# Where the softmax denominators, the filler and the value products stand within a half segment of attention

### What is the reference?

```python
mod = (_silu(L0_c) @ L0_wmod).reshape(L0_c.shape[0], 6, 1, -1)
sa, ca, ga, sb, cb, gb = (mod[:, i] for i in range(6))
ga = (2 * (ga >= 0) - 1) * jnp.maximum(jnp.abs(ga), 0.25)
gb = (2 * (gb >= 0) - 1) * jnp.maximum(jnp.abs(gb), 0.25)
h = _layernorm(x) * (1 + ca) + sa
x = x + ga * attn(h)       # layernorm, q k v, softmax(q k^T / 8) v, Wo
h = _layernorm(x) * (1 + cb) + sb
x = x + gb * ffn(h)        # x_dq = round(h * 127 / max|h|) rescaled;  x_dq @ ternary.T + bias
```

### Which lines change?

On TensorE the denominators of half segment `h` move from round 0 of `h + 1` to the end of round 3 of `h`, behind a wait for the last exponential of `h`. The filler of position 0 is split over rounds 0 and 1 (4 of 8 products each; it was whole in round 1), the filler of position 1 is whole in round 2 (it was split over 2 and 3), and rounds 2 and 3 hold 4 and 2 pairs of value products (3 and 3). The order of the units in bank 7 becomes position 0, position 1, denominators.

On VectorE the denominators come ahead of the segment's output, the reciprocals are parted from `normalise`, and normalising comes after the evacuation of position 1. The sums of the modulation come in pairs in every second half segment (8 of them per part, as before), and the ternary weights in pairs in half segments 45, 47, 57 and 59 (one in each of 42 to 49 before), with two buffers for their transposes.

```diff
-    tern = sb("tern", [128, D], BF16, 202)
+    terns = [sb("tern0", [128, D], BF16, 202), sb("tern1", [128, D], BF16, 138)]
...
-    for h in range(65):
-        for pos in (-1, 0, 1):
-            u = ("D", h - 1, 0) if pos < 0 else (FX, FY)[pos].get(h)
-            if u and u[1] >= 0:
+    for h in range(64):
+        for pos, u in ((0, FX.get(h)), (1, FY.get(h)), (2, ("D", h, 0))):
+            if u:
                 IDX[(h, pos)] = len(PLACE)
                 PLACE[u] = (h, pos)
...
-    PARTW = {w + kc: (n, kc, j) for n, (_, w, j) in enumerate(PART) for kc in range(8)}
+    MODS = {w + kc: (8 * n + kc - 1, 8 * n + kc)
+            for n, (_, w, j) in enumerate(PART) for kc in (1, 3, 5, 7)}
...
-                if h + 2 in PARTW:
-                    n, kc, _ = PARTW[h + 2]
-                    mod_load(PART[n][0], kc, 8 * n + kc)
+                for n in MODS.get(h + 2, ()):
+                    mod_load(PART[n // 8][0], n % 8, n)
...
+            def reciprocals():
+
+                v.drain()
+                for q in (0, 32, 64, 96):
+                    v.tensor_copy(dsw[q:q + 32, :], dsum[q ^ 32:(q ^ 32) + 32, :])
+                v.drain()
+                v.tensor_tensor(dsw[:, :], dsum[:, :], dsw[:, :], ALU.add)
+                v.drain()
+                v.reciprocal(ru[:, :], dsw[:, :])
+                v.drain()
+                v.tensor_copy(rt[:, 1, :].rearrange("p (b c) -> p b c", c=32),
+                              ru[:, :].unsqueeze(2).broadcast_to([128, 16, 32]))
...
             def normalise(n):
                 p, qb = seg(n)
-                v.drain()
-                for q in (0, 32, 64, 96):
-                    v.tensor_copy(dsw[q:q + 32, :], dsum[q ^ 32:(q ^ 32) + 32, :])
-                v.drain()
-                v.tensor_tensor(dsw[:, :], dsum[:, :], dsw[:, :], ALU.add)
-                v.drain()
-                v.reciprocal(ru[:, :], dsw[:, :])
-                v.drain()
-                v.tensor_copy(rt[:, 1, :].rearrange("p (b c) -> p b c", c=32),
-                              ru[:, :].unsqueeze(2).broadcast_to([128, 16, 32]))
                 v.drain()
                 v.transpose(rt[:, 0, :], rt[:, 1, :])
...
                 if i == 0:
                     v.wait_ge(d_pk, 32)
                 else:
-                    v.wait_ge(d_tt, 16 * i)
+                    v.wait_ge(s_tn, i)
...
+                if i >= 2:
+                    v.wait_ge(d_tt[i % 2], 16 * (i // 2))
+                v.tensor_scalar(terns[i % 2][:, :], enc[:, :], 1.0, gbc[:, o:o + 1],
...
+                if h >= 1:
+                    denominators(h - 1)
                 if h >= 2 and h % 2 == 0:
                     head_out(h // 2 - 1)
-                if h >= 1:
-                    denominators(h - 1)
                 if h in NGAP:
                     norm_out(h)
                 evacuate(h, 0)
                 if h >= 2 and h % 2 == 0:
+                    reciprocals()
+                for n in MODS.get(h, ()):
+                    mod_sum(n % 8, n, PART[n // 8][2])
+                evacuate(h, 1)
+                if h >= 2 and h % 2 == 0:
                     normalise(h // 2 - 1)
-                if h in PARTW:
-                    n, kc, j = PARTW[h]
-                    mod_sum(kc, 8 * n + kc, j)
-                if 42 <= h < 50:
-                    ternary(h - 42)
+                if h in (45, 47, 57, 59):
+                    i = 2 * (45, 47, 57, 59).index(h)
+                    ternary(i)
+                    ternary(i + 1)
...
-                evacuate(h, 1)
+            denominators(63)
             head_out(31)
-            denominators(63)
+            reciprocals()
             normalise(31)
...
                     else:
                         pv(8 * h - 2)
                         pv(8 * h - 1)
-                        dn(h - 1)
+                    fill(h, 0, range(0, 4))
                 elif b == 1:
                     norm(h)
-                    fill(h, 0, range(0, 8))
+                    fill(h, 0, range(4, 8))
                 elif b == 2:
...
-                    for s in range(8 * h, 8 * h + 3):
+                    for s in range(8 * h, 8 * h + 4):
                         pv(s)
-                    fill(h, 1, range(0, 4))
+                    fill(h, 1, range(0, 8))
                 else:
-                    fill(h, 1, range(4, 8))
-                    for s in range(8 * h + 3, 8 * h + 6):
+                    for s in range(8 * h + 4, 8 * h + 6):
                         pv(s)
-            t.wait_ge(s_exp, NS)
+                    t.wait_ge(s_exp, 8 * h + 8)
+                    dn(h)
             pv(NS - 2)
             pv(NS - 1)
-            dn(63)
```

More of the change, by code:

```diff
@@ L170, in build_nc @@
     d_m = [sem(f"d_m{i}") for i in range(2)]
-    d_pk, d_tt = sem("d_pk"), sem("d_tt")
+    d_pk = sem("d_pk")
+    d_tt = [sem(f"d_tt{i}") for i in range(2)]
     d_wo = [sem(f"d_wo{i}") for i in range(4)]
@@ L271, in _ @@
                 sy.wait_ge(s_tn, i + 1)
-                sy.dma_start_transpose(wtf[:, :, o * 128:(o + 1) * 128], tern[:, :]
-                                       ).then_inc(d_tt, 16)
+                sy.dma_start_transpose(wtf[:, :, o * 128:(o + 1) * 128],
+                                       terns[i % 2][:, :]
+                                       ).then_inc(d_tt[i % 2], 16)
             for i in range(4):
@@ L634, in denominators @@
                     v.tensor_tensor(dsum[:, :], dsum[:, :], rt[:, 0, 0:512:32], ALU.add)
-            def normalise(n):
-                p, qb = seg(n)
+            def reciprocals():
                 v.drain()
@@ L647, in normalise @@
                               ru[:, :].unsqueeze(2).broadcast_to([128, 16, 32]))
+            def normalise(n):
+                p, qb = seg(n)
                 v.drain()
@@ L718, in ternary @@
                 v.drain()
-                v.tensor_scalar(tern[:, :], enc[:, :], 1.0, gbc[:, o:o + 1],
+                if i >= 2:
+                    v.wait_ge(d_tt[i % 2], 16 * (i // 2))
+                v.tensor_scalar(terns[i % 2][:, :], enc[:, :], 1.0, gbc[:, o:o + 1],
                                 ALU.subtract, ALU.mult).then_inc(s_tn, 1)
@@ L1008, in _ @@
                         t.wait_ge(s_fe, len(PLACE))
-                        t.wait_ge(d_tt, 128)
+                        t.wait_ge(d_tt[0], 64)
+                        t.wait_ge(d_tt[1], 64)
                     if i >= 2:
```

### What does the profiler show before the change?

One profiled execution on the slowest core, in us unless ns is written; L12 is line 12 of the kernel. 1 busy time (PEld: TensorE's weight loads), 2 busy tenths in 40 slices (PEclk: granted clock), 3 DMA queues, 4 the chain that ended last, 5 costly groups with the idle time before them and its releaser, 6 DMA issues.

```text
span 890.1 us, 14823 instructions; the slowest of 8 cores (881.4 to 890.1 us)
## 1 busy us (share of the span) xinstructions
PE 706.4 (79%) x4576; PEld 244.7 (27%) x4576; DVE 551.4 (62%) x1222; ACT 653.2 (73%) x726; POOL 112.4 (13%) x156
## 2 busy tenths in 40 slices
PE   0940998999999888888879787887887767879877
PEld 0410433323333222222223222222222222324332
DVE  5187734455456456666666666666664466788885
ACT  1034874998989999989977897797999893554452
POOL 1030001000000111101110111001000011223331
PEclk9975999999999999999989999999999999989999
DMA  8999251020020114124132114232210233355534
GB/s 225 313 254 147 54 72 25 5 20 2 1 25 2 48 29 91 48 73 83 61 119 25 49 48 84 25 84 60 60 49 1 96 100 114 104 145 154 161 101 166
DMA packets 77581, 73.84 MB, mean 83 GB/s; under 512 B 61760, under 2 KB 63808, under 8 KB 77504
## 3 DMA queue, kind: packets, MB, share of 16 engines
q1 hardware_dynamic: 51344, 39.86, 17.0%
q0 software_dynamic: 26160, 33.04, 16.2%
HBM read 60.31 MB, written 8.39 MB: 77 GB/s over the span
## 4 chain that ended last, share of the span: by engine, by line
PE 42%; DVE 21%; ACT 15%; issue 10%; DMA 6%; DVEq 3%; SPq 1%; ACTq 1%; POOL 1%; POOLq 0%
PE PS L925 11%; ACT pr L461 11%; PE PS L863 10%; PE PS L881 6%; PE PS L870 5%; DMA x2T<-yr 3%; DVE rt L629 3%; PE PS L807 2%; DVE x L761 2%; DVE hr L791 2%; DVE hr L794 2%; ACT jkb L469 2%; DMA wst<-wmod 2%; PE PS L1014 2%; PE PS L831 1%
## 5 line engine op out<-in xcount | busy, mean ns | idle before, releaser
L461 ACT ACTIVATE pr<-PS,negB 128x1024 bf16<-128x1024 f32 x512 | 524.6, 1130 | 68.7 <-PE PS L865 64.7
L863 PE MATMUL PS<-q_st,k_st 64*128 64x512 bf16 x512 | 154.7, 382 | 56.1 <-ACT pr L461 54.3
L865 PE MATMUL PS<-q_st,k_st 64*128 64x512 bf16 x512 | 156.4, 386 | 0.0
L870 PE MATMUL PS<-pr,vv 128*64 128x512 bf16 x512 | 148.2, 392 | 0.6 <-ACT pr L461 0.6
L872 PE MATMUL PS<-pr,vv 128*64 128x512 bf16 x512 | 148.3, 392 | 0.0
L863 PEld LDWEIGHTS PS<-q_st,k_st 64*128 64x128 bf16 x512 | 30.5, 93 | 165.8 <-issue 165.8
L881 PE MATMUL PS<-pr,onesb 128*32 128x512 bf16 x1024 | 68.3, 387 | 9.3 <-DVE vv L688 3.9
L1014 PE MATMUL PS<-wtf,qT 128*128 128x512 bf16 x256 | 61.5, 398 | 17.1 <-DVE x L768 17.1
L925 PE MATMUL PS<-x2T,wk 128*128 128x512 bf16 x224 | 57.3, 402 | 13.7 <-DVE rt L629 13.0
L870 PEld LDWEIGHTS PS<-pr,vv 128*64 128x64 bf16 x512 | 40.8, 109 | 96.4 <-issue 83.5
L998 PE MATMUL PS<-wop,attn 128*128 128x512 bf16 x256 | 59.1, 386 | 7.3 <-DVE x L761 7.3
(11 more groups left out here) (138 smaller groups left out, 945.0 us busy)
## 6 DMA issues: line engine op xcount, KB each, us to landing
wst<-wmod POOLq DMA_DIRECT2D x32, 512.0 KB, 3.9
wst<-wmod SPq DMA_DIRECT2D x16, 512.0 KB, 19.3
xr<-x SPq DMA_DIRECT2D x16, 512.0 KB, 4.4
out<-x SPq DMA_DIRECT2D x16, 512.0 KB, 3.9
xt<-x SPq DMA_DIRECT2D x8, 512.0 KB, 13.0
xt<-x POOLq DMA_DIRECT2D x8, 512.0 KB, 9.9
wos<-wo POOLq DMA_DIRECT2D x8, 512.0 KB, 4.9
wq<-wq POOLq DMA_DIRECT2D x8, 256.0 KB, 5.6
```

Source lines behind the costliest of these rows:

```text
L461: a.activation(pr(s)[:, :], bank2(2 * (s % 3)), AF.Exp, bias=negB[:, c:c + 1], scale=0.125).then_inc(s_exp, 1)
L863: t.matmul(PS[:, b, :], k_st[0:64, p % 2, e], q_st[0:64, p % 2, c], start=True, stop=True)
L865: t.matmul(PS[:, b + 1, :], k_st[64:128, p % 2, e], q_st[64:128, p % 2, c], start=True, stop=True, tile_position=(64, 0)).then_inc(s_qk, 1)
L870: t.matmul(PS[0:64, 6, :], vvs[p // 4][:, j, 2 * (p % 4), :], pr(s)[:, 0:512], start=(j == 0), stop=(j == 15))
```

### How fast was the old version?

| | before |
|---|---|
| median of 3 runs | 893.21 us (891.3, 893.21, 911.32) |
| the profiled execution, its own time | 891.74 us |
| span of its slowest core (8 cores: 881.4 to 890.1) | 890.1 us |
| TensorE busy | 706.4 us (79%) |
| ScalarE busy | 653.2 us (73%) |
| VectorE busy | 551.4 us (62%) |
| first exponential starts / last one ends | 149.6 / about 739.5 us |
| the 512 exponentials: busy, idle before them until TensorE's scores | 524.6 us, 64.7 us |
| mean granted TensorE clock of the core, share of full speed | 0.957 |

### Did it help?

Change in run time: +1.2%.

The kernel became slower, not faster. It takes 903.87 us (median of 4 runs, 901.88 to 906.56) against 893.71 us before; the ratio is 1.0125 with a 95% interval from 1.0079 to 1.017. One of the four runs before, of 911.32 us, was in a slower state of the chip: it counts in the median of 893.71 us and not in the ratio.

A forecast was written before the change was run, and what follows sets the result against it. ScalarE's exponentials were taken to pace attention, with a 0.61 us wait for scores per half segment. Savings of 14 + 5 + 1 less 1 us lost gave 19 us: predicted 874 us, range 861 to 888.

The forecast's parts named there:

- TensorE was the limit of the regular gap, and the change balances its rounds: Attention: rounds 0 and 1 take 4.9 us against 4.1 us of exponentials; rebalancing removes most of ScalarE's 0.61 us wait.
- VectorE would keep 0.2 to 0.3 us per half segment, and 14 us would be saved: Attention: 0.2 to 0.3 us of the wait stays; about 0.4 us saved in some 34 half segments, 14 us.
- 5 us saved in the stage of the value filler (half segments 0 to 15): First sixteen half segments: value filler whole in round 2, its evacuation holding the denominators; 0.3 us saved each, 5 us.
- 1 us lost by the work in pairs: Stage of gates, sums and ternary weights: VectorE's work in pairs, 2.6 us or more at once, loses 1 us on balance.
- 1 us from denominators that start earlier at the end: End of attention: the last denominators start earlier, saving 1 us.
- The strongest way to the other side: In attention, VectorE's paired work holds transposes some 3 us and waiting denominators stall TensorE; about 898 us; slower given 0.06.

### Why was the prediction wrong?

**The main cause.** The kernel takes 903.9 us, where 893.7 us were measured before and 874 us forecast. The change made TensorE need VectorE's transposed denominators 2.3 us earlier, while VectorE delivers them only 1.4 us earlier. In most odd half segments from 16 on the filler now waits 1.41 us for them, and ScalarE 1.33 to 1.45 us, where ScalarE had waited 0.61 to 0.72 us in nearly every half segment, odd and even. That eats all that the better balance of TensorE's rounds gave, and where VectorE has a little more to do, it costs more than it gave. Two runs show it. With TensorE's program untouched and only the normalising of a segment (1.47 us of VectorE) moved behind that transpose, the kernel took 865.6 us instead of 903.9 us. With VectorE's program untouched and only the filler moved back out of round 0 into round 1, it took 873.0 us. The granted clock is not behind the regular gap: around a wait of 1.41 us it was 1.00 (405.0 to 408.0 us and 408.4 to 411.4 us). The two places where the gaps grew most are told below: half segments 16 to 31, by 3.8 us, and 56 to 63, by 5.6 us.

**TensorE was the limit of the regular gap, and the change balances its rounds: right.** The forecast read the gap of 0.61 us per half segment from rounds 0 and 1, whose 4.9 us stood against 4.1 us of exponentials. After the change the even half segments have no gap at all. With the later normalising alone put into the kernel before, its 0.61 us stayed to the hundredth, and with the later normalising in the kernel after the regular gap is 0.00 us. In half segments 16 to 31 that is 10.5 against 1.2 us. These two kernels differ in VectorE's order too, so that this is the gain of the whole change there and not of TensorE's rounds alone.

**VectorE would keep 0.2 to 0.3 us per half segment, and 14 us would be saved: this step failed.** It kept 1.33 us in each second one, 0.67 us on average, which is what was there before (0.61 to 0.72 us), so the 14 us did not come. The forecast saw the right wait: the filler waited already 0.56 us for the transpose, and 8 us of work lay ahead of it. But it took the new wait to be about as long as the old one. Counted from the scores of round 0 of an even half segment, on rows of one pair in either trace:

| | before | after |
|---|---|---|
| TensorE could start the filler of the odd half segment | 414.93 - 403.50 = 11.43 us | 424.60 - 415.43 = 9.17 us |
| VectorE let it start | 415.49 - 403.50 = 11.99 us | 426.01 - 415.43 = 10.58 us |
| wait | 0.56 us | 1.41 us |

The first line is the second less the wait. The rows of the pair before; the filler of the odd half segment follows the last of them at 415.49:

```profile
403.50 0.37 PE L863 MATMUL PS<-q_st,k_st 64*128 64x512 bf16 x1 [0.53 <-ACT pr L461]
...
406.67 0.69 DVE L601 TENSOR_REDUCE nrm<-PS 128x1 f32<-128x512 f32 x1
...
413.18 1.28 DVE L662 SCALAR_TENSOR_TENSOR macc<-wst,sc,macc 128x1024 f32<-128x1024 f32 x1
...
414.52 0.72 DVE L629 STREAM_TRANSPOSE rt<-PS 128x512 f32<-128x512 f32 x1
```

The rows of the pair after:

```profile
415.43 0.39 PE L873 MATMUL PS<-q_st,k_st 64*128 64x512 bf16 x1
...
426.01 1.02 PE L935 MATMUL PS<-x2T,wq 128*128 128x512 bf16 x4 [1.41 <-DVE rt L630]
```

VectorE's timeline after, in that pair, shows why the second line could not follow the first:

```profile
418.54 0.69 DVE L602 TENSOR_REDUCE nrm<-PS 128x1 f32<-128x512 f32 x1 [1.15 <-PE PS L948]
...
420.22 0.69 DVE L688 CAST k_st<-PS 128x512 bf16<-128x512 f32 x1
...
421.53 0.70 DVE L641 COPY dsw<-dsum 32x16 f32<-32x16 f32 x4
...
423.39 0.71 DVE L653 STREAM_TRANSPOSE rt<-rt 128x512 f32<-128x512 f32 x1
424.17 0.69 DVE L655 TENSOR_TENSOR attn<-ot,rt 128x512 bf16<-128x512 f32 x1
425.04 0.72 DVE L630 STREAM_TRANSPOSE rt<-PS 128x512 f32<-128x512 f32 x1 [0.17 <-DVE attn L655]
```

VectorE idles 1.15 us until TensorE's norm product of round 1, which still comes 3.1 us behind round 0. From there to the transpose of the denominators lie 6.50 us of work with hardly a break, against 7.85 us before (406.67 to 414.52); what it shed is one sum of 1.28 us. The work did not start earlier either: its first operation waits for TensorE's round 1.

The Trainium skill's page "TensorE: Matmul & The Clock Gate", section "Architectural detail: the array is 16× 32×32, not 1× 128×128", calls VectorE's queue a strict FIFO. The trace agrees: the transpose that TensorE needs, ready since 405.93, stood behind two operations that nobody was waiting for until 407.56.

**The granted clock fell behind the longest of these waits: missing from the sum.** Ahead of the transpose that half segment 17 needs (and 25, 41 and 49) VectorE evaluates two guards instead of one and waits 0.88 us for GpSimd between them. The filler then waits 2.53 us. The kernel after:

```profile
317.60 1.50 PE L935 MATMUL PS<-x2T,wk 128*128 128x512 bf16 x4 [2.53 <-DVE rt L630]
319.03 0.60 PE L873 MATMUL PS<-q_st,k_st 64*128 64x512 bf16 x1
```

and its windows (columns: us, then busy time of TensorE, its weight loads, VectorE, ScalarE and GpSimd, then the granted clock, DMA share, GB/s):

```profile
312.00:317.00 5.00, 3.06 (x32) 0.77 (x28) 4.22 (x12) 4.69 (x5) 1.99 (x4) 1.00 0.44 136
317.60:320.60 3.00, 3.00 (x10) 0.75 (x11) 0.11 (x1) 0.75 (x1) 0.00 (x0) 0.57 0.10 38
```

The granted clock was 1.00 and, after the idle 2.53 us, 0.57 over the next 3 us: mostly at 1.2 GHz, the lower of its two levels. Four filler products took 1.50 us instead of 1.02 us, and the scores behind them 0.60 instead of 0.39 us each, so ScalarE waited 3.15 us. In the median of the cores half segments 16 and 17 together went from 1.3 to 3.7 us of gaps, and 24 and 25 from 1.8 to 3.2 us, which is nearly all of the 3.8 us that 16 to 31 lost. With the normalising moved, half segments 17 and 25 kept 0.53 and 0.44 us. At the lower clock the products of 512 columns start 0.42 to 0.43 us apart (698.08, 698.50 and 698.93 in the trace after), and at the full one 0.21 to 0.24 us apart (419.89, 420.13, 420.34 and 420.56). The same page of the Trainium skill, section "Wait — 56ns, not 53.3ns?", gives 426.7 ns and 215.7 ns for back-to-back products of that size, and the trace agrees with both to 0.03 us.

**5 us saved in the stage of the value filler (half segments 0 to 15): wrong, 0.9 us more idle there.** The forecast let the order of the evacuations cost something, but not enough. Even with the later normalising the half segments 0 to 15 keep 13.3 us of gaps in the new order, against 11.2 us in the old one, so here the new order costs a little by itself. The trace after shows where: the value filler is evacuated at 221.05 only, behind the reciprocals (219.35 to 221.14), and the denominators wait for it, as the forecast had it.

```profile
221.05 0.41 DVE L692 CAST vv<-PS 128x256 bf16<-128x256 f32 x1
...
221.61 1.05 PE L891 MATMUL PS<-pr,onesb 128*32 128x512 bf16 x16 [0.61 <-DVE vv L692]
```

ScalarE's gap behind this is 0.63 us (223.14), and it stays at 0.63 us with the normalising moved. No run changed this place alone.

**1 us lost by the work in pairs: too small, and the places matter more than the pairing.** Half segments 56 to 63 went from 1.5 to 7.1 us, and back to 1.9 us when the ternary weights went back to one in each of 42 to 49. Of these 5.2 us the pair in 57 shows for 1.9 us: it holds the transpose that the filler of 58 needs (wait 1.86 us at 706.24), on all cores. The others are mostly gaps of 1.7 to 1.9 us at the start of 57 (on 5 of 8 cores) and of 58, with the granted clock at 0.50 just before them (682 to 684 and 692 to 694 us on core 0). They stood before the first ternary operation of 57 (701.93 on core 4, where the gap at the start of 58 ended at 701.69). The one at the start of 58 was there on all 8 cores after and on 3 of 8 with the weights moved; why is open. Put ahead of the transposes of the even half segments 42 to 48 instead, the weights cost 1.2 to 2.2 us in each odd one behind them, and the kernel was no faster (906.3 us).

**1 us from denominators that start earlier at the end: not seen.** From the end of the last exponential to ScalarE's first operation of the tail it took 8.1 us before and 8.2 us after, in the median of the cores.

**The strongest way to the other side** was VectorE holding back the transposes, with 898 us. That is the mechanism that came about, with two differences: it is the regular order in even half segments (reciprocals, normalising) that holds them, seen as a stall in every odd one, and the pairs of sums stand in odd half segments, which have room. The other part of it, denominators that wait for the evacuation of filler in their own half segment, stayed small outside the stage of the value filler: the idle time ahead of all denominators is 9.0 us after and 9.3 us before.

### What carries over to other kernels?

When work on the limiting engine is moved earlier, write down for each input from another engine when it was needed and when it will be, and compare the shift with what that engine can shed from the chain that leads to it; here 2.3 us stood against 1.4 us. In an in-order engine put what another engine waits for ahead of what nobody waits for: here 1.47 us moved behind one transpose were worth 38 us. A reordering that gives nothing can still be right once the next wait is taken away: the new order and the later normalising gave 27 us together, the later normalising alone 19 us, and the new order alone cost 10 us.

### What did the runs show of the hardware?

TensorE's clock fell behind short waits. In the kernel after it fell behind 2.53 us of idling (315.07 to 317.60), behind 1.86 us (704.38 to 706.24; granted clock 0.50 from 707.2 to 710.0 us), and behind idle stretches of 0.70, 0.65 and 1.40 us close to each other (0.50 from 697.1 to 699.0 us, the scores at 697.11 took 0.58 us). The last case does not always do it: with the ternary weights one per half segment, core 6 had the same stretches of 0.70, 0.65 and 1.40 us, and its scores behind them (701.13) took 0.37 us at a granted clock of 1.00. Behind waits of 1.41 us that came alone it stayed at 1.00. Where a wait was 2.86 us instead of 1.62 us, with a ternary weight ahead of the transpose, ScalarE's gap was 3.85 us instead of 1.55 us.

With all eight cores at work and TensorE busy 62.8 to 65.0 of 70 us, the granted clock was 1.00 on every core in the stage of the value filler (170 to 240 us before), so nothing was lost to the clock there.
